# Two half-tile transposing loads, warm-ups that wait for no scatter, and row additions moved between GpSimd and VectorE, in a fused MoE and state-space block

## The chip, the cores and the metric

The kernel runs on 1 core of one Trainium2 chip. The metric is the device time of one execution in microseconds (us), lower is better; the profiled execution is one further run of the same program.

## What is computed

The input is x, 8 sequences of 512 tokens with 128 channels, float32. A mixture-of-experts feed-forward (FFN) stands on either side of a state-space mixer, each behind a layer norm and added back:

```python
x = x + 0.5 * ffn(layernorm(x))
x = x + mixer(layernorm(x))
x = x + 0.5 * ffn(layernorm(x))

# ffn: 8 experts, hidden size 512, the two best experts of each token
logits = h @ Wr.T + br
topk_vals, topk_idx = top_k(logits, 2); topk_w = softmax(topk_vals)
for e in range(8):
    cw = sum(topk_w * (topk_idx == e))
    out += cw[:, None] * (gelu(h @ W1[e].T + b1[e]) @ W2[e].T + b2[e])
ffn = layernorm(out + h) * ln_w + ln_b

# mixer
x1 = h @ w1.T + b;  c = silu(depthwise_conv(x1, 3 taps));  s = ssm(c)   # scan, 16 states
mixer = (s * silu(h @ v1.T + b)) @ w2.T + b
```

## The kernel before

The 4096 tokens form two groups g of 2048, each a tile of 128 partitions x 16 steps x 128 channels, handled by four "quads" k of 4 steps. The group's residual stream lies in `resid[:, g]`, its normed rows in `xn[:, g]`. The FFN comes in four runs r: runs 0 and 1 are the first FFN of groups 0 and 1, runs 2 and 3 the second; so there are two rounds of tiles with the mixer between them.

One run: TensorE (PE) turns the rows and makes router logits; VectorE (DVE) chooses two experts per token (`choose`), counts, and `ranks` on PE and `place_slots` on DVE give each token a slot in a list that is sorted by expert. GpSimd (POOL) then scatters the rows (split in two half-precision parts, high and low) into `slot_x` in DRAM by 32 indirect DMAs (L542). That list is cut into 20 tiles of 256 slots (the last has 128); each half of a tile, 128 rows, belongs to one expert. `load_tile` (L450) is issued on SyncE's queue (SP): one transposing DMA of 256 rows brings a tile into one of `RING` = 4 slots `tile_x`, behind a wait for `z_ready` of the tile four before it. PE makes the hidden layer (`hidden`, L930: 24 products of 128x128 per tile), ScalarE (ACT) applies GELU and rounds the high part (`gelu`, L696), DVE makes the low part (`split_hidden`, L1399), PE multiplies by the second weights (`result`, L948, 24 products, two tiles behind), DVE scales and adds the bias (`take_result`, L1409), SP stores to `slot_y` (`store_tile`, L458). `take_result` waits until the store that last used its half of `tile_y` (two tiles before) has landed. `result` of tile n waits until the result of tile n-2 was taken.

After a run, POOL gathers each token's two result rows by 32 indirect DMAs (`gather`, L547, behind `tile_out`, that is after the last store has landed). DVE adds them with their shares (`collect_pick`, L1508), measures (`measure`, bn_stats), finds scale and shift (`find_norm`), and the rows are normed by ACT or DVE (`apply_norm`), scaled by half the norm weight and added to `resid` (`scale_rows` and `add_rows` on DVE; `add_second_rows`, L586, on POOL for quads 0 to 2 of group 1).

SP's order in a round: four loads; then for i = 0..21 the load of tile i + 4 (for i of 16 to 19: tile i - 16 of the round's second run) and the store of tile i - 2. The second run's load of tile 4 stands behind the store of tile 19 of the first.

DVE's order in `tiles` (L1498): per tile `split_hidden`, then `take_result` of two tiles before. In the round's second run, the picks of the first run's quads are collected at fixed tiles (i = 6 and 8, 10 and 12, 14 and 16, 18); quad 3's second pick is collected behind the loop and ahead of the last two `take_result`.

The mixer on PE: `turn_normed`, `gate_product`, `conv`, `scan_inputs`, `output_product`, `finish_mixer` (L1062). In `finish_mixer` a product with the identity (`start_project`, L1037: two instructions on 512 columns) puts `resid` into the bank, `project` adds the output projection, and ACT copies the sum back to `resid` (`copy_mixed`, L725). PSUM has 8 banks that the small steps use in the fixed order of the list `aux`; `wait_all_emptied` (L912) waits until the last eight were read. `warm_up` (L887) issues float32 products of ones, two instructions each, that nothing reads. Before each round PE waits for `wait_all_emptied(("ranks", ..))` (emptied by `place_slots` at L1311) and for the first scatter, then issues 8 of them.

## Time and profile before

| | |
|---|---|
| time, median of 3 runs | 490.05 us (488.51 to 491.19) |
| profiled execution, its own time | 490.46 us |
| its span, first to last instruction | 488.7 us |
| PE busy in the span | 356.4 us (73%) |
| DVE busy | 381.1 us (78%) |
| ACT busy | 290.4 us (59%) |
| POOL busy | 291.5 us (60%) |
| mean granted TensorE clock | 0.841 |

The span stands for the whole but 1.8 us. Busy shares mix stages of different kinds: start up to 65 us, first round 68 to 184, mixer with its norms up to 317, second round 321 to 435, last gather and output from 435. What ends last has to be read stage by stage.

### The profile page before, as it was taken

To read this page: it belongs to the slowest core of one execution; us is meant where nothing else is said; L and a number is where in the kernel's file an instruction comes from. 1 tells how busy PE (TensorE), PEld (TensorE's weight loads), DVE (VectorE), ACT (ScalarE), POOL (GpSimd) and SP (SyncE) were. 2 spreads that over 40 slices of the span, in tenths; PEclk is the share of its full clock that TensorE was granted. 3 is DMA by queue.
4 is the path that set the end of the run, shared out by engine and by line. 5 is a ranking of instruction groups with operands and counts; after the bars stand their busy time and mean duration, and the time that the engine had idled before them with its cause. 6 is when DMAs were issued, how large, how long until landed. Compare 5 with 4: busy or idle time off the path is not lost. (4 is left out here: it accounts for less than half of the span.)

```text
span 488.7 us, 13048 instructions
## 1 busy us (share of the span) xinstructions
PE 356.4 (73%) x4683; PEld 336.3 (69%) x4683; DVE 381.1 (78%) x1081; ACT 290.4 (59%) x395; POOL 291.5 (60%) x297
## 2 busy tenths in 40 slices
PE   8790069999999950699985999399999999920000
PEld 8360068999899950699775997389999999910000
DVE  5998929999988979956888563848876689877776
ACT  4746718888788833442336834758888888814120
POOL 6177778770177855785140677468760478737771
PEclk9565569999999995699977999679999999985555
DMA  8954944664375631111000111255664487523321
GB/s 286 390 151 95 345 105 99 162 139 112 81 162 133 142 82 49 50 44 50 1 1 1 35 54 51 59 87 121 148 157 101 101 159 135 125 66 129 81 72 57
DMA packets 85888, 53.97 MB, mean 110 GB/s; under 512 B 56514, under 2 KB 77250, under 8 KB 85314
## 3 DMA queue, kind: packets, MB, share of 16 engines
q1 hardware_dynamic: 77636, 36.35, 27.9%
q0 software_dynamic: 8192, 16.79, 14.3%
q8 instruction: 40, 0.66, 0.6%
q14 instruction: 20, 0.16, 0.1%
HBM read 16.38 MB, written 26.25 MB: 87 GB/s over the span
## 5 line engine op out<-in xcount | busy, mean ns | idle before, releaser
L558 POOL DMA_INDIRECT stage<-slot_y,slots x128 | 140.3, 1096 | 92.3 <-issue 91.7
L542 POOL DMA_INDIRECT slot_x<-halves,slots x128 | 135.2, 1056 | 78.7 <-DVE halves L1258 39.9
L702 ACT ACTIVATE hid<-z_ps,scales 128x1024 f32<-128x1024 f32 x80 | 87.3, 1091 | 42.4 <-PE z_ps L945 34.2
L1404 DVE SCALAR_TENSOR_TENSOR split_buf<-hid,scales,split_buf 128x1024 f16<-128x1024 f32 x40 | 51.3, 1283 | 27.4 <-ACT split_buf L706 24.5
L1404 DVE SCALAR_TENSOR_TENSOR turned<-hid,scales,turned 128x1024 f16<-128x1024 f32 (+1 forms) x40 | 49.1, 1228 | 13.1 <-ACT turned L706 8.0
L943 PE MATMUL z_ps<-tile_x,W 128*128 128x128 f16 x320 | 57.5, 223 | 1.5 <-DMA tile_x<-slot_x 1.5
L960 PE MATMUL y_ps<-W,split_buf 128*128 x320 | 55.7, 219 | 2.5 <-DVE split_buf L1404 2.0
L944 PE MATMUL z_ps<-tile_x,W 128*128 128x128 f16 x320 | 57.4, 223 | 0.0
L945 PE MATMUL z_ps<-tile_x,W 128*128 128x128 f16 x320 | 57.3, 223 | 0.0
L960 PE MATMUL y_ps<-W,turned 128*128 x304 | 53.1, 219 | 5.1 <-DVE tile_y L1415 5.1
L962 PE MATMUL y_ps<-W,split_buf 128*128 x320 | 55.7, 219 | 0.0
L961 PE MATMUL y_ps<-W,split_buf 128*128 x320 | 55.7, 219 | 0.0
L962 PE MATMUL y_ps<-W,turned 128*128 x304 | 53.0, 219 | 0.0
L961 PE MATMUL y_ps<-W,turned 128*128 x304 | 53.0, 219 | 0.0
L706 ACT ACTIVATE split_buf<-hid,scales 128x1024 f16<-128x1024 f32 x40 | 45.9, 1148 | 3.6
L1415 DVE SCALAR_TENSOR_TENSOR tile_y<-y_ps,scales,vec 128x128 f32<-128x128 f32 x156 | 47.0, 343 | 0.3
L647 ACT ACTIVATE xn<-resid,shift,rstd 128x128 f32<-128x128 f32 (+1 forms) x80 | 32.3, 481 | 24.0 <-DVE shift L1229 24.0
L706 ACT ACTIVATE turned<-hid,scales 128x1024 f16<-128x1024 f32 (+1 forms) x40 | 44.2, 1106 | 3.6
L1513 DVE SCALAR_TENSOR_TENSOR xn<-stage,share,xn 128x128 f32<-128x128 f32 x96 | 27.2, 345 | 10.2 <-DMA stage<-slot_y,slots 9.9
L890 PE MATMUL y_ps<-ones 128*128 128x128 f32 x70 | 16.3, 429 | 24.9 <-DVEq L1663 18.6
L960 PEld LDWEIGHTS y_ps<-W,turned 128*128 128x128 f16 x304 | 29.7, 98 | 6.4 <-DVE tile_y L1415 6.1
L960 PEld LDWEIGHTS y_ps<-W,split_buf 128*128 128x128 f16 x320 | 31.3, 98 | 3.3 <-issue 1.4
(278 smaller groups left out, 1082.1 us busy)
## 6 DMA issues: line engine op xcount, KB each, us to landing
slot_y<-tile_y SPq DMA_DIRECT2D x76, 128.0 KB
slot_x<-tile_y SPq DMA_DIRECT2D x2, 2560.0 KB, 9.4
resid<-in_x SPq DMA_DIRECT2D x8, 256.0 KB, 9.8
stage<-in_W1T SPq DMA_DIRECT2D x1, 2048.0 KB, 14.1
stage<-in_W2T SPq DMA_DIRECT2D x1, 2048.0 KB, 18.3
slot_x<-halves,slots POOLq DMA_INDIRECT x128
stage<-slot_y,slots POOLq DMA_INDIRECT x128, 2.5
vec<-in_vectors SPq DMA_DIRECT2D x1, 1024.0 KB, 11.1
```

The lines of the kernel that those rows point to most:

```text
L542: pool.indirect_dma_start(out=slot_x[g], in_=halves[:, g, j, :], in_offset=None, out_offset=bass.IndirectOffsetOnAxis(ap=slots[:, g, k, j: ...
L558: pool.indirect_dma_start(out=stage[:, g, k, j, :], out_offset=None, in_=slot_y[g], in_offset=bass.IndirectOffsetOnAxis(ap=slots[:, g, k, ...
L702: nc.scalar.activation(hid[:, half, :, rows], z_ps[half][:, :, rows], ACT.Gelu, scale=INV1).then_inc(gelu_done, 1)
L706: nc.scalar.activation(hid_hi[tile.slot][:, :, rows], hid[:, half, :, rows], ACT.Copy, scale=SH).then_inc(hi_ready, 1)
L943: nc.tensor.matmul(z, w_hi, x_hi[:, at], start=True, stop=False)
L944: nc.tensor.matmul(z, w_hi, x_lo[:, at], start=False, stop=False)
L945: ins = nc.tensor.matmul(z, w_lo, x_hi[:, at], start=False, stop=True)
L960: nc.tensor.matmul(y, hid_hi[tile.slot][:, c, at], w_hi, start=(c == 0), stop=False)
L961: nc.tensor.matmul(y, hid_hi[tile.slot][:, c, at], w_lo, start=False, stop=False)
L962: ins = nc.tensor.matmul(y, hid_lo[tile.slot][:, c, at], w_hi, start=False, stop=(c == FC - 1))
L1404: nc.vector.scalar_tensor_tensor(hid_lo[tile.slot][:, :, rows], hid[:, half, :, rows], SH, hid_hi[tile.slot][:, :, rows], ALU.mult, ALU.su ...
L1415: ins = nc.vector.scalar_tensor_tensor(tile_y[:, half, s], y_ps[half][:, s * D:(s + 1) * D], INVY, b2_flat[:, bass.ds(e, D)], ALU.mult, AL ...
```

## The change

Five things are changed.

1. Each tile is loaded by two transposing DMAs of 128 rows (one for the last tile), each with its own semaphore per ring slot; PE waits for a half where it uses it. POOL's waits ahead of the second scatters count both.
2. Before each round PE no longer waits for the scatter. Round one: 18 warm-ups behind `wait_all_emptied(("ranks", 1))`. Round two: 12 warm-ups behind `wait_all_emptied(("logits", 3))`; `ranks(3)` is placed in a bank that no tile uses (`place`), so `place_slots` need not have read it.
3. In `tiles` on DVE both picks of the first run's quad 3 are collected behind the last two `take_result`.
4. Group 1's first FFN: POOL scales and adds all four quads; `apply_norm` of quad 2 goes from ACT to DVE, and DVE's `scale_rows` and `add_rows` of quad 3 go away.
5. Group 1's mixer: no `start_project`; DVE adds the projection from PSUM to `resid` (`add_mixed`) ahead of each `measure` of x3, and ACT's four `copy_mixed` go away.

```diff
-        tile_in = [sem(f"tile_in{k}") for k in range(RING)]
+        tile_in = [[sem(f"tile_in{k}_{s}") for s in range(2)] for k in range(RING)]
...
+        place = dict(aux_index)
+        place[("ranks", 3)] = -(-place[("ranks", 3)] // BANKS) * BANKS
+
         def bank(key):
-            return banks[aux_index[key] % BANKS]
+            return banks[place[key] % BANKS]
...
-        VECTOR_NORMED = [(("c", 0), 0), (("a", 0), 0), (("a", 0), 1), (("c", 1), 0), (("c", 1), 3), (("a", 1), 0), (("x", 2), 0)]
+        VECTOR_NORMED = [(("c", 0), 0), (("a", 0), 0), (("a", 0), 1), (("c", 1), 0), (("c", 1), 2), (("c", 1), 3), (("a", 1), 0), (("x", 2), 0)]
...
+        def half_loads(slot, s, tiles_done):
+
+            return sum(1 for n in range(slot, tiles_done, RING) if s < halves_of(n % TILES))
...
-                sp.dma_start_transpose(out=tile_x[tile.slot],
-                                       in_=slot_x[r % GROUPS][i * TILE:(i + 1) * TILE, :])\
-                    .then_inc(tile_in[tile.slot], 16)
+                for s in range(halves_of(i)):
+                    first = i * TILE + s * P
+                    sp.dma_start_transpose(out=tile_x[tile.slot][:, :, s * P:(s + 1) * P],
+                                           in_=slot_x[r % GROUPS][first:first + P, :])\
+                        .then_inc(tile_in[tile.slot][s], 16)
...
-            add_second_rows(1, 0, 1, 2)
+            add_second_rows(1, 0, 1, 2, 3)
...
-            apply_norm(("c", 1), 2)
             turn_rows(2, 2)
...
-            copy_mixed(1, 0)
             copy_turned("yT", 1, 3)
-            copy_mixed(1, 1)
-            copy_mixed(1, 2)
-            turn_rows(3, 0)
-            copy_mixed(1, 3)
-            for k in (1, 2, 3):
+            for k in range(QUADS):
                 turn_rows(3, k)
...
-                        if s == 0 and chunks[0] == 0:
-                            pe.wait_ge(tile_in[tile.slot], tile.slot_laps * 16 + 16)
-                            if n >= 2:
+                        if chunks[0] == 0:
+                            pe.wait_ge(tile_in[tile.slot][s], 16 * half_loads(tile.slot, s, n + 1))
+                            if n >= 2 and s == 0:
                                 pe.wait_ge(gelu_done, n - 1)
...
             def project(g, k):
                 key = ("o", g, k)
+                if g > 0:
+                    wait_bank(pe, key)
                 evicted(pe, "yT", g, [k])
                 for i in range(4):
                     ins = nc.tensor.matmul(bank(key)[:, i * D:(i + 1) * D], turned[:, 1 + 4 * k + i, :],
-                                           projT[:, 4, :], start=False, stop=(i == 3))
+                                           projT[:, 4, :], start=(g > 0), stop=(g > 0 or i == 3))
...
                 for k in (0, 1, 2):
-                    start_project(g, k)
+                    if g == 0:
+                        start_project(g, k)
...
-                start_project(g, 3)
+                if g == 0:
+                    start_project(g, 3)
...
             ranks(1)
+            wait_all_emptied(("ranks", 1))
+            warm_up(18)
             pe.wait_ge(weights_ready, 1)
-            wait_all_emptied(("ranks", 1))
-            pe.wait_ge(scattered[0], 16 * 2 * STEPS)
-            warm_up(8)
             tiles(0)
...
             ranks(3)
-            wait_all_emptied(("ranks", 3))
-            pe.wait_ge(scattered[0], 16 * 2 * STEPS * 2)
-            warm_up(8)
+            wait_all_emptied(("logits", 3))
+            warm_up(12)
             tiles(GROUPS)
...
-                    for quad in range(QUADS):
+                    for quad in range(QUADS - 1):
                         if i == 6 + 4 * quad:
                             collect_pick(r - 1, quad, 0)
...
-                collect_pick(first, QUADS - 1, 1)
                 for i in range(TILES - LAG, TILES):
                     n = (first + 1) * TILES + i
                     take_result(tile_at(n), owned[n])
+                collect(first, [QUADS - 1])
                 measure(("c", first), QUADS - 1)
...
+            def add_mixed(g, k):
+                key = ("o", g, k)
+                wait_unit(dve, key)
+                x_at = resid[:, g, 4 * k:4 * k + 4, :]
+                freed(nc.vector.tensor_tensor(x_at, x_at, bank(key).rearrange("p (j c) -> p j c", j=4), ALU.add), key)
+                wait_emptied(dve, key)
...
-            for k in range(QUADS):
-                measure(("x", 2), k)
+            measure(("x", 2), 0, 1)
+            apply_norm(("c", 1), 2)
+            measure(("x", 2), 2, 3)
             apply_norm(("c", 1), 3)
-            scale_rows(("c", 1), 3)
-            add_rows(1, 3)
-            measure(("a", 1), 3)
-            for k in (0, 1, 2):
+            for k in range(QUADS):
                 dve.wait_ge(rows_added, k + 1)
                 measure(("a", 1), k)
...
             for k in range(QUADS):
+                add_mixed(1, k)
                 measure(("x", 3), k)
```

## Rows read from the trace of the kernel before

**Rows 1.** Chain that ended last, two pieces: start us, us, what.

```profile
434.45 1.76 DMA slot_y<-tile_y
...
474.76 2.57 DMA stage<-slot_y,slots
```

**Rows 2.** Timeline, start of round one: start us, us, engine line, tiles, [idle before <-releaser].

```profile
61.99 0.16 DVE L1311 SCALAR_TENSOR_TENSOR start_f<-start_f,y_ps 128x8 f32<-128x8 f32 x1
...
64.83 3.75 PE L890 MATMUL y_ps<-ones 128*128 128x128 f32 x16 [3.88 <-DMA slot_x<-halves,slots]
68.37 0.31 PE L943 MATMUL z_ps<-tile_x,W 128*128 128x128 f16 x1
...
71.01 1.11 ACT L702 ACTIVATE hid<-z_ps,scales 128x1024 f32<-128x1024 f32 x1 [11.62 <-PE z_ps L945]
```

**Rows 3.** Windows: stretch, length, busy PE PEld DVE ACT POOL, then granted clock.

```profile
70.00:71.00 1.00, 1.00 (x16) 1.00 (x15) 0.00 (x0) 0.00 (x0) 0.95 (x1) 0.74 0.75 197
...
323.00:324.00 1.00, 1.00 (x19) 1.00 (x18) 0.00 (x0) 0.36 (x1) 0.69 (x2) 0.95 0.07 25
```

**Rows 4.** Timeline of PE and ACT, start of round two.

```profile
315.22 0.56 PE L882 MATMUL z_ps<-rank,before 128*128 128x8 f32 x2 [6.20 <-DVE rank L1293]
...
317.53 3.75 PE L890 MATMUL y_ps<-ones 128*128 128x128 f32 x16 [1.32 <-DVEq L314]
...
323.64 1.11 ACT L702 ACTIVATE hid<-z_ps,scales 128x1024 f32<-128x1024 f32 x1 [4.98 <-issue]
```

**Rows 5.** L454's transposing loads on SP: duration of the issue in ns, min/median/max.

```profile
L454 SPq DMA_TRANSPOSE tile_x<-slot_x x40: 1186/1219/2093, 64.7 to 412.9; - x40
```

**Rows 6.** Timeline of SP and PE, round two: two stores in turn, and the turn of the runs.

```profile
356.18 0.36 SPq L462 DMA_DIRECT2D slot_y<-tile_y  x1
...
358.86 0.36 SPq L462 DMA_DIRECT2D slot_y<-tile_y  x1
...
382.43 1.19 SPq L454 DMA_TRANSPOSE tile_x<-slot_x  x1
...
385.01 0.23 PE L943 MATMUL z_ps<-tile_x,W 128*128 128x128 f16 x1 [0.74 <-DMA tile_x<-slot_x]
```

**Rows 7.** Timeline of DVE, end of round one (first row) and of round two.

```profile
181.74 1.14 DVE L1513 SCALAR_TENSOR_TENSOR xn<-stage,share,xn 128x128 f32<-128x128 f32 x4 [2.40 <-DMA stage<-slot_y,slots]
...
429.28 1.13 DVE L1513 SCALAR_TENSOR_TENSOR xn<-stage,share,xn 128x128 f32<-128x128 f32 x4
...
432.54 1.14 DVE L1513 SCALAR_TENSOR_TENSOR xn<-stage,share,xn 128x128 f32<-128x128 f32 x4 [0.82 <-DMA stage<-slot_y,slots]
433.82 0.87 DVE L1415 SCALAR_TENSOR_TENSOR tile_y<-y_ps,scales,vec 128x128 f32<-128x128 f32 x3
```

**Rows 8.** Timeline of POOL, DVE and PE ahead of group 1's mixer.

```profile
244.64 1.27 POOL L593 TENSOR_TENSOR xn<-xn,vec 128x512 f32<-128x512 f32 x1
...
248.18 1.74 DVE L1530 TENSOR_TENSOR xn<-xn,vec 128x512 f32<-128x512 f32 x1
...
251.62 3.59 DVE L1187 BATCH_NORM_STATS2 st<-resid 128x6 f32<-128x128 f32 x16
...
260.43 1.97 PE L843 MATMUL z_ps<-ident,xn 128*128 128x128 f32 x8 [5.05 <-DVE xn L1240]
```

**Rows 9.** Timeline of PE and DVE, end of group 1's mixer.

```profile
294.33 1.02 PE L1041 MATMUL y_ps<-resid,ident 128*128 128x512 f32 x2
...
294.54 0.69 DVE L1625 TENSOR_TENSOR stage<-z_ps,halves 128x512 f32<-128x512 f32 x1 [1.09 <-PE z_ps L1027]
...
296.91 0.60 PE L843 MATMUL z_ps<-ident,stage 128*128 128x128 f32 x4
...
301.01 0.87 DVE L1187 BATCH_NORM_STATS2 st<-resid 128x6 f32<-128x128 f32 x4 [5.78 <-ACT resid L728]
303.27 2.68 DVE L1187 BATCH_NORM_STATS2 st<-resid 128x6 f32<-128x128 f32 x12 [1.39 <-ACT resid L728]
```

**Rows 10.** Timeline of DVE in the last gather, its second part.

```profile
459.79 1.14 DVE L1542 SCALAR_TENSOR_TENSOR xn<-stage,share,xn 128x128 f32<-128x128 f32 x4 [1.71 <-DMA stage<-slot_y,slots]
```

More of the change, by code:

```diff
@@ L292, in build @@
         aux_index = {key: n for n, key in enumerate(aux)}
+        place = dict(aux_index)
+        place[("ranks", 3)] = -(-place[("ranks", 3)] // BANKS) * BANKS
         def bank(key):
-            return banks[aux_index[key] % BANKS]
+            return banks[place[key] % BANKS]
         def wait_bank(pe, key):
-            n = aux_index[key]
+            n = place[key]
             if n >= BANKS:
@@ L306, in wait_emptied @@
         def wait_emptied(eng, key):
-            n = aux_index[key]
+            n = place[key]
             eng.wait_ge(aux_free[n % BANKS], n // BANKS + 1)
         def freed(ins, key):
-            ins.then_inc(aux_free[aux_index[key] % BANKS], 1)
+            ins.then_inc(aux_free[place[key] % BANKS], 1)
         def free_now(eng, key):
-            eng.sem_inc(aux_free[aux_index[key] % BANKS], 1)
+            eng.sem_inc(aux_free[place[key] % BANKS], 1)
         def evicted(eng, kind, index, quads):
@@ L322, in token_rows @@
             return ap[g * TOKENS:(g + 1) * TOKENS, :].rearrange("(p j) d -> p j d", p=P)
-        VECTOR_NORMED = [(("c", 0), 0), (("a", 0), 0), (("a", 0), 1), (("c", 1), 0), (("c", 1), 3), (("a", 1), 0), (("x", 2), 0)]
+        VECTOR_NORMED = [(("c", 0), 0), (("a", 0), 0), (("a", 0), 1), (("c", 1), 0), (("c", 1), 2), (("c", 1), 3), (("a", 1), 0), (("x", 2), 0)]
         SCALAR_NORMED = [(("x", 0), k) for k in range(QUADS)] + [(("x", 1), k) for k in range(QUADS)]
         SCALAR_NORMED += [(("c", 0), k) for k in (1, 2, 3)] + [(("a", 0), 2), (("a", 0), 3)]
-        SCALAR_NORMED += [(("c", 1), k) for k in (1, 2)] + [(("a", 1), k) for k in (1, 2, 3)]
+        SCALAR_NORMED += [(("c", 1), 1)] + [(("a", 1), k) for k in (1, 2, 3)]
         SCALAR_NORMED += [(("x", 2), k) for k in (1, 2, 3)] + [(("x", 3), k) for k in range(QUADS)]
@@ L535, in scatter @@
                     for slot in range(RING):
-                        pool.wait_ge(tile_in[slot], 16 * len(range(slot, TILES * (g + 1), RING)))
+                        for s in range(2):
+                            pool.wait_ge(tile_in[slot][s], 16 * half_loads(slot, s, TILES * (g + 1)))
                 pool.wait_ge(slots_ready, r + 1)
@@ L1183, in measure @@
                         dve.wait_ge(x_in[g][quad], 16)
-                    if key in (("x", 2), ("x", 3)):
+                    if key == ("x", 2):
                         wait_emptied(dve, ("o", g, quad))
@@ L1605, in add_out_bias @@
                                                w2b_bc.unsqueeze(1).to_broadcast([P, STEPS, D]), ALU.add))
-                dve.sem_inc(bias_added, 1)
+                if g == 0:
+                    dve.sem_inc(bias_added, 1)
             def scan_states(g, k):
@@ L1682, in _ @@
             apply_norm(("c", 1), 0)
+            measure(("x", 2), 0, 1)
+            apply_norm(("c", 1), 2)
+            measure(("x", 2), 2, 3)
+            apply_norm(("c", 1), 3)
             for k in range(QUADS):
-                measure(("x", 2), k)
-            apply_norm(("c", 1), 3)
-            scale_rows(("c", 1), 3)
-            add_rows(1, 3)
-            measure(("a", 1), 3)
-            for k in (0, 1, 2):
                 dve.wait_ge(rows_added, k + 1)
```

## The prediction

> **What bounds the kernel now.** I read the chain that ended last first. Its tail is POOL's last 32 gathers; it begins with the landing of the last result store, 1.76 us behind 434.45, and ends with a gather landing 2.57 us behind 474.76 [rows 1]. Nothing of the change lies behind that store but the order of two collects. So the question is how much earlier the last store is issued. Then I went back through the timeline, stage by stage, asking which wait ends last.
>
> In the rounds SP's stores come 2.68 us apart [rows 6]: 48 products at 0.056 us, PE at the high clock. That is 40 tiles per round, and nothing in the change makes this pace faster. What can move is (a) the start of each round, (b) the turn from a round's first run to its second, (c) the end of each round, (d) DVE's chain ahead of group 1's mixer, where PE sits 5.05 us for a normed quad [rows 8], (e) the end of that mixer, where DVE sits 5.78 us for ACT's copy [rows 9].
>
> **The change part by part** (minus is earlier; each term against the trace's own places).
>
> *Start of round one.* PE issues 8 warm-ups at 64.83 when the scatter has landed, starts tile 0 at 68.37, so 0.443 us per warm-up at the low clock, and ACT gets tile 0 at 71.01 [rows 2]. The clock was low until the middle of 70 to 71 (mean 0.74, so it rose near 70.5, 5.6 us behind the first warm-up) [rows 3]. After: the bank is read at 62.15 [rows 2]; warm-ups run from 62.3. If the clock again rises 5.6 us on, 12.4 of the 18 run by 67.9 and the other 5.6 take 0.22 us each: 69.1. Tile 0's 24 products at 0.056 us give 70.5 for ACT instead of 71.0: **-0.5**. Its first half, issued when the scatter has landed at 64.8, is there before that. Bounds -0.2 (rise half a microsecond later) to -0.9.
>
> *The two loads per tile.* SP pays 1.22 us per load now [rows 5]. A 128-row load is in no row; it lies between a plain store's 0.36 us [rows 6] and the full 1.22. Half the rows should cost the fixed part and half of the rest, 0.36 + 0.43 = 0.8; I take 0.8. Then SP spends 2 x 0.8 + 0.36 + three gaps of 0.04 = 2.1 of 2.68 us per tile: hidden, with a load issued three tiles (8 us) ahead of its use. What shows is the turn of the runs only: tile 4's load is issued at 382.43 behind the store of tile 19, and PE waits 0.74 us for its landing at 385.0 [rows 6], 2.58 us on, of which 1.19 is the issue. With halves the first lands 0.4 us earlier, the second 0.4 us later than the whole did, where PE wants it 0.67 us behind the first; the tile's end comes 0.3 earlier. Two rounds: **-0.6**; bounds -1.2 (issue 0.6) and +1.0 (issue 1.19, both halves).
>
> *End of round one.* DVE now waits 2.40 us for the last gathered rows of quad 3 [rows 7], then takes tiles 38 and 39. After, it takes them first, and the first pick (1.13 us) too fills that wait; behind the landing at 181.74 only the second pick (1.14) and the measure stand, no longer two results. That is **-0.9** for the norm chain into the mixer; POOL's gather for group 1 starts some 4 us earlier too, but its consumer has no wait on the path. Bounds -0.5 to -0.9.
>
> *DVE's chain ahead of group 1's mixer.* Quad 3's scale takes 1.74 us on DVE at 248.18, and the addition about as much; DVE starts its 16 bn_stats at 251.62 and ends at 255.2 [rows 8]. After: POOL's quads take 1.27 + 1.28 us each plus gaps, 2.6; quad 1 starts at 244.64 [rows 8], so without a break quads 1 to 3 are done at 247.3, 249.9 and 252.5. That asks for quad 2's norm from DVE by 247.3 and quad 3's by 249.9; DVE has them near 245.2 and 248.1 (1.1 us each, between the measures). DVE measures quads 0 to 2 meanwhile and quad 3 from 252.6 to 253.5. 255.2 less 253.5 is **-1.7**. From both sides: -1.9, and 0 if the engines slow each other (rival 2). ACT's lost norm is not on the path.
>
> *PE's clock there.* PE's first eight instructions at 260.43 take 1.97 us [rows 8] against 0.60 for four at high clock [rows 9]. Coming 1.7 us earlier behind its warm-ups it may find the clock still high. No row shows that gap; worth 0 to -1.6, I take **-0.3**.
>
> *End of the mixer.* Three identity products from 294.33 hold `turn_gated` until 296.91, though DVE's last gate is ready at 294.54 + 0.69 = 295.23 [rows 9]; they go: 1.6 us. From there the first projection ends 2.5 us on, at 297.8 instead of 299.4. DVE then does four times add and measure. The add has the shape of the gate product: 0.69, plus 0.87 and gaps, 1.64 each: 297.85 + 6.56 = 304.4 against the old end 303.27 + 2.68 = 305.95 [rows 9], so **-1.6**. PE's transposes wait on the adds but the last logits end near 306, before `choose` needs them. Bounds -1.0 to -1.7.
>
> *Start of round two.* Before: ranks at 315.22, a wait of 1.32 for `place_slots`, 8 warm-ups from 317.53, tile 0 at ACT at 323.64: 8.4 us [rows 4]; the clock rose near 323.1 [rows 3], 5.5 us behind the warm-ups' start. After: ranks 1.0, 12 warm-ups of 0.443 = 5.3, tile 0 at the high clock 1.4: 7.7. **-0.7**; 0 if the rise comes late, -1.0 if early. The data is no limit: what ended last before the old warm-ups was DVE's `place_slots`, not the scatter, and the new start lies behind both.
>
> *End of round two.* At 429.28 a collect (1.13) holds back the last `split_hidden` and `take_result`; at 432.54 another (1.14) waits for the gather, and the last results are taken at 433.82 + 0.87 = 434.7 [rows 7]. Without them tile 77 is taken at 430.5 and PE has tile 79 done near 431.6. But the last take waits for the store of tile 77 to land, 1.8 us (the 1.76 of [rows 1]): 432.3, and ends near 432.7. **-1.9** (-1.5 to -2.7 if that landing is quicker). POOL is free: its gather before has landed by 432.5 [rows 7]. The cost: DVE enters the tail 0.4 us later against a gather chain 1.9 us earlier, 2.3 us tighter. It waits 1.71 us in the second part [rows 10] and as much again in the third, so it is late once by 0.6 and recovers.
>
> **Sum.** 0.5 + 0.6 + 0.9 + 1.7 + 0.3 + 1.6 + 0.7 + 1.9 = 8.2 us. 490.46 - 8.2 = 482.3; the profiled execution is 0.4 us above the median of the runs, so **482.0**.
>
> **Rivals.**
> 1. *SP becomes the bound (the slower side).* Place: a tile's two issues and one store on SP. It decides at (2.68 - 0.36 - 0.12) / 2 = 1.10 us per half. If an issue costs its 1.19 whatever its rows, SP needs 2.86 us per tile: 0.18 over for the 16 loads behind the turn, 2.9, twice, and the turn itself loses 1.0 instead of winning 0.6: 482.0 + 7.4 = 489.4. Some issues last up to 2.09 us [rows 5]; at a mean of 1.3 per half SP needs 3.08, 0.4 over: the first run's 5.4 us of cover go in 13 tiles (1.2 lost), the second run loses 8; per round 9.2, in all 482.0 + 1.6 + 18.4 = **502**. For it: no row shows that halves are cheaper. Against: a plain transfer of 128 KB issues in 0.36, so most of 1.19 goes with what is transposed.
> 2. *POOL and DVE hold each other up.* DVE's scale took 1.74 us beside POOL's work [rows 8], a two-input operation. If DVE's norms (one input tensor) stretch likewise, by 1.5 us each, quad 3's reaches POOL past 250 and POOL's own steps grow: the term of 1.7 goes, **483.7**. The Trainium skill (GPSIMD Engine Reference, Key points) says that POOL shares its SBUF interfaces with VectorE and that VectorE instructions in a 2-port mode or with two SBUF inputs contend; by that rule the long scale is explained, and the DVE norms next to POOL would suffer if they run in such a mode. It also calls VectorE about twice as fast at elementwise work, by which moving quad 3 to POOL should lose; 1.27 against 1.74 in the rows says otherwise while both are busy.
> 3. *The clock does not follow the warm-ups*, or DVE does not catch up in the tail. The two starts give 0 (+1.2) and the tail gives back the 1.9: **485**.
>
> **How the numbers follow.** Forecast as summed 0.62; rival 2 0.10, rival 3 0.12; rival 1 in its mild form 0.09, in its hard form 0.07. Best ends together: 0.9 + 1.2 + 0.9 + 1.9 + 1.6 + 1.7 + 1.0 + 2.7 = 11.9, so 478.2. Worst ends together: 0.2 + 0.5 + 1.0 + 1.5 - 1.0 = 2.2, so 487.9. Both at once are rare; the runs shown before scatter by 1.3 us about their median. Range 477.5 to 487.5, which leaves out rival 1. What this kernel's measurement can tell from no change is about 0.5%, 2.5 us: faster is below 487.6. Faster 0.82, same 0.10, slower 0.08.
>
> **What would show it.** SP: the issue of a half near 0.8 us, stores still 2.68 apart. PE: warm-ups from 62.3 in round one; tile products with no wait on `tile_x` beyond 0.4 us; after `ranks(3)` no gap. POOL: four quads back to back. DVE: the last bn_stats of quad 3 within 1 us of POOL's end; adds of 0.69 us from PSUM; the last results taken ahead of the collects. ACT: tile 0 of round two some 5 to 6 us earlier than 323.6. The prediction is wrong if a half's issue exceeds 1.1 us, or if `split_hidden` or PE shows new waits inside the rounds.

## The result, and the profile after

| | before | after |
|---|---|---|
| median | 490.6 us (4 runs) | **545.57 us** (544.7 to 548.97, 4 runs) |
| ratio, 95% interval | | **1.1147** (1.111 to 1.1183) |
| profiled execution: own time, span | 490.46, 488.7 | 545.8, 543.8 |
| last take (`take_result`) of round one, from the first load on | 119.2 | 145.3 |
| first GELU of round two to its last take | 111.0 | 138.2 |

The forecast was 482.0 us, 477.5 to 487.5; the kernel became 11.5% slower. The two rounds grew by 26 and 27 us, everything else together by 1.8 us of the span (the first load came 1.05 us later, the stretch between the rounds is 0.3 us longer, the tail 0.5 us). The page of the kernel after, busy times (first) and the shares by engine of the chain that ended last (second):

```profile
PE 374.4 (69%) x4703; PEld 345.9 (64%) x4703; DVE 386.2 (71%) x1087; ACT 287.9 (53%) x387; POOL 295.2 (54%) x299
...
SPq 28%; PE 21%; DVE 21%; DMA 13%; issue 7%; POOL 6%; ACT 2%; DVEq 1%; POOLq 0%; ACTq 0%
```

28% of 543.8 us, 152 us of the chain, are SP's queue. The loads by duration (min/median/max ns), and SP's timeline, that answer to [rows 5] and [rows 6]:

```profile
L463 SPq DMA_TRANSPOSE tile_x<-slot_x x80: 1167/1247/2681, 65.8 to 471.2; - x80
...
110.46 2.46 SPq L463 DMA_TRANSPOSE decay<-slot_x  x2
112.97 1.04 SPq L471 DMA_DIRECT2D slot_y<-tile_y  x1
114.06 2.46 SPq L463 DMA_TRANSPOSE readout<-slot_x  x2
116.56 0.58 SPq L471 DMA_DIRECT2D slot_y<-tile_y  x1
117.18 2.46 SPq L463 DMA_TRANSPOSE tile_x<-slot_x  x2
```

A half costs what the whole did. The forecast took 0.8 us, the median is 1.25; two of them are 2.46. The store, 0.36 before, is 0.58 with SP never idle. So the quickest tile takes 2.46 + 0.05 + 0.58 + 0.04 = 3.13 us of SP, where PE needs 2.68. The waits of SP (first two rows) and of PE (us in total, times, longest) show who waits for whom now:

```profile
SPq L471 <- DVE tile_y L1421: 25.4, 25, 2.8
SPq L463 <- PE z_ps L949: 11.4, 11, 2.0
```

```profile
PE y_ps L964 <- DVE tile_y L1421: 24.7, 29, 2.5
PE z_ps L947 <- DMA tile_x<-slot_x: 11.8, 18, 1.9
PE z_ps L947 <- DMA decay<-slot_x: 5.2, 7, 1.4
```

PE waits in two ways for the same queue: for a tile that SP issued late, and, through DVE's takes, for a store that SP issued late. The second is the longer. The DMA engines themselves are no limit: from 80 to 180 us their busy share is 0.46, and 0.57 in the kernel before. SP itself hardly rests: some 20 of the 25.4 us in its first row are gaps in its timeline, nearly all at the turns of the runs and behind the last loads, and of the 11.4 us in its second row only 1 us is a gap, the rest lies inside of issues that lasted long. On DVE's timeline at the end of round one the last takes stand behind the landing of stores:

```profile
206.04 0.60 DVE L1421 SCALAR_TENSOR_TENSOR tile_y<-y_ps,scales,vec 128x128 f32<-128x128 f32 x2
207.45 0.61 DVE L1421 SCALAR_TENSOR_TENSOR tile_y<-y_ps,scales,vec 128x128 f32<-128x128 f32 x2 [0.81 <-DMA slot_y<-tile_y]
210.69 0.35 DVE L1421 SCALAR_TENSOR_TENSOR tile_y<-y_ps,scales,vec 128x128 f32<-128x128 f32 x1 [2.63 <-DMA slot_y<-tile_y]
210.96 2.31 DVE L1519 SCALAR_TENSOR_TENSOR xn<-stage,share,xn 128x128 f32<-128x128 f32 x8
```

### The profile page after: what moved, and what is told of

It reads as the page before. It is cut to its first block, busy times and chain, and to the rows that moved or that the text cites. A ratio compares the mean times of both kernels' runs of the same rounds, so it can differ in the third digit from the quotient of the medians.

```text
span 543.8 us, 13165 instructions
## 1 busy us (share of the span) xinstructions
PE 374.4 (69%) x4703; PEld 345.9 (64%) x4703; DVE 386.2 (71%) x1087; ACT 287.9 (53%) x387; POOL 295.2 (54%) x299
## 4 chain that ended last, share of the span: by engine, by line
SPq 28%; PE 21%; DVE 21%; DMA 13%; issue 7%; POOL 6%; ACT 2%; DVEq 1%; POOLq 0%; ACTq 0%
SPq L463 23%; DMA slot_y<-tile_y 9%; POOL stage L568 5%; SPq L471 4%; DVE st L1193 2%; DVE tile_y L1421 2%; DVE W L1402 2%; DVE xn L1246 2%; PE z_ps L847 1%; PE z_ps L901 1%; PE z_ps L947 1%; DVE xn L1519 1%; PE z_ps L949 1%; PE z_ps L948 1%; PE z_ps L1031 1%
## 5 line engine op out<-in xcount | busy, mean ns | idle before, releaser
L552 POOL DMA_INDIRECT slot_x<-halves,slots x128 | 137.1, 1071 | 73.2 <-issue 37.8
L947 PE MATMUL z_ps<-tile_x,W 128*128 128x128 f16 x320 | 59.0, 225 | 12.0 <-DMA tile_x<-slot_x 11.8
L964 PE MATMUL y_ps<-W,turned 128*128 x304 | 55.1, 224 | 16.7 <-DVE tile_y L1421 15.7
L964 PE MATMUL y_ps<-W,split_buf 128*128 x320 | 56.8, 222 | 10.2 <-DVE tile_y L1421 9.0
L948 PE MATMUL z_ps<-tile_x,W 128*128 128x128 f16 x320 | 58.8, 224 | 0.0
L949 PE MATMUL z_ps<-tile_x,W 128*128 128x128 f16 x320 | 58.7, 224 | 0.0
L965 PE MATMUL y_ps<-W,split_buf 128*128 x320 | 56.6, 221 | 0.0
L966 PE MATMUL y_ps<-W,split_buf 128*128 x320 | 56.6, 221 | 0.0
L966 PE MATMUL y_ps<-W,turned 128*128 x304 | 55.0, 224 | 0.0
L965 PE MATMUL y_ps<-W,turned 128*128 x304 | 54.9, 223 | 0.0
L716 ACT ACTIVATE turned<-hid,scales 128x1024 f16<-128x1024 f32 (+1 forms) x40 | 44.2, 1106 | 3.6
L947 PEld LDWEIGHTS z_ps<-tile_x,W 128*128 x320 | 32.3, 101 | 15.3 <-DMA tile_x<-slot_x 15.2
L894 PE MATMUL y_ps<-ones 128*128 128x128 f32 x98 | 20.0, 395 | 23.4 <-DVEq L1677 20.9
```

The lines of the kernel that those rows point to most:

```text
L552: pool.indirect_dma_start(out=slot_x[g], in_=halves[:, g, j, :], in_offset=None, out_offset=bass.IndirectOffsetOnAxis(ap=slots[:, g, k, j: ...
L716: nc.scalar.activation(hid_hi[tile.slot][:, :, rows], hid[:, half, :, rows], ACT.Copy, scale=SH).then_inc(hi_ready, 1)
L947: nc.tensor.matmul(z, w_hi, x_hi[:, at], start=True, stop=False)
L948: nc.tensor.matmul(z, w_hi, x_lo[:, at], start=False, stop=False)
L949: ins = nc.tensor.matmul(z, w_lo, x_hi[:, at], start=False, stop=True)
L964: nc.tensor.matmul(y, hid_hi[tile.slot][:, c, at], w_hi, start=(c == 0), stop=False)
```

## The experiments

The kernels ran in four groups, each beside the kernel before: e1 to e4, e5 to e8, e9 to e12, e13 to e15. Its medians there were 489.6, 489.6, 489.8 and 489.9 us, and ratios are to those.

### Is it the loads? Part 1 taken out, and part 1 alone

e1 loads whole tiles again (one semaphore per slot), all else as changed:

```diff
-                for s in range(halves_of(i)):
-                    first = i * TILE + s * P
-                    sp.dma_start_transpose(out=tile_x[tile.slot][:, :, s * P:(s + 1) * P],
-                                           in_=slot_x[r % GROUPS][first:first + P, :])\
-                        .then_inc(tile_in[tile.slot][s], 16)
+                sp.dma_start_transpose(out=tile_x[tile.slot],
+                                       in_=slot_x[r % GROUPS][i * TILE:(i + 1) * TILE, :])\
+                    .then_inc(tile_in[tile.slot], 16)
...
```

> The changed kernel with part 1 undone: each tile again by one transposing load of 256 rows with one semaphore; parts 2 to 5 as changed. Theory: the loss of 55 us is SP's queue, two issues of 1.25 us and a store per tile, so with whole loads it is all gone and the other parts show: in the changed kernel's own trace they gave about 0.5 less than nothing at round one's start, 0.7 at round two's start, 1.3 at the mixer's end, 0.3 ahead of it; with the two round ends as forecast (0.9 and 1.9) some 485 us. Rival (another part, such as the collects put last or the warm-ups, carries much of the loss): clearly above 490, up to 545.

Measured: 488.44 us, ratio 0.9979 (0.9953 to 1.0006). e2 is the kernel before with part 1 alone.

> The kernel before with part 1 alone: two transposing loads of 128 rows per tile. Theory (SP's queue alone): each round 26 us longer as in the changed kernel, so 540 to 550 us. Rival (the parts only together cost): well under 530.

Measured: 541.79 us, ratio 1.1056 (1.101 to 1.1103), and SP's queue leads its chain with 26%. So part 1 is the whole loss, some 52 to 57 us, and parts 2 to 5 together give at most 0.5% instead of the 7.6 us forecast.

### The number of transfers or their rows?

e3: the kernel before, each tile as two transfers of 256 rows x 128 columns.

```diff
+                for s in range(2):
+                    sp.dma_start_transpose(out=tile_x[tile.slot][:, s:s + 1, :],
+                                           in_=slot_x[r % GROUPS][i * TILE:(i + 1) * TILE, s * D:(s + 1) * D])\
+                        .then_inc(tile_in[tile.slot], 16)
...
```

> The kernel before with each tile loaded by two transposing loads of 256 rows x 128 columns (the high parts, then the low parts) in place of one of 256 rows x 256 columns. If an issue costs 1.2 us whatever it moves: 540 to 550 us, as with the halves by rows. If the price goes with the 128-column blocks and not with the rows: about 0.6 to 0.8 us per issue, SP under 2.68 us per tile, and 488 to 492 us.

Measured: 544.67 us, ratio 1.1123 (1.1082 to 1.1164). e4 prices the issue by itself, 24 transposing loads on SP between the rounds, each waited for:

> The kernel before with 24 extra transposing loads on SP into a free buffer between the rounds, each waited for: 3 each of 16, 64, 128, 192, 256 and 512 rows x 256 columns, then 256 and 128 rows x 128 columns. Nothing reads them; POOL's third scatter waits for them, so the time may grow by up to some 20 us. Theory (flat issue): 1.2 us on the queue for 16 to 256 rows. Rival (fixed part and a part by rows, the forecast's): 0.4 at 16 rows, 0.8 at 128, 1.2 at 256, 2.0 at 512. 512 rows says whether larger loads are cheaper by the row.

Measured: the kernel stays at 490.0 us. Duration of the issue (min/median/max ns), three each of 16, 128, 256 and 512 rows of 256 columns, then 128 rows of 128 columns:

```profile
L476 SPq DMA_TRANSPOSE split_buf<-slot_x x3: 1097/1112/1135, 186.6 to 191.3; - x3
...
L484 SPq DMA_TRANSPOSE split_buf<-slot_x x3: 1168/1168/1174, 202.3 to 208.7; - x3
...
L492 SPq DMA_TRANSPOSE split_buf<-slot_x x3: 1187/1189/1190, 218.6 to 223.8; - x3
L496 SPq DMA_TRANSPOSE split_buf<-slot_x x3: 1225/1226/1235, 227.0 to 233.9; - x3
...
L504 SPq DMA_TRANSPOSE split_buf<-slot_x x3: 1094/1102/1522, 243.8 to 248.4; - x3
```

From 4,096 to 131,072 elements the issue goes from 1.11 to 1.23 us. It is a price per transfer: 1.1 us and a tenth for the size.

### A queue that is full, or a price per transfer?

e5: halves for even tiles only.

```diff
+                if tile.slot % 2:
+                    sp.dma_start_transpose(out=tile_x[tile.slot],
+                                           in_=slot_x[r % GROUPS][i * TILE:(i + 1) * TILE, :])\
+                        .then_inc(tile_in[tile.slot][0], 16)
+                    return
                 for s in range(halves_of(i)):
...
```

> The changed kernel, but only tiles of even number are loaded in two halves; the odd ones in one load of 256 rows. Theory (SP's queue is the bound, an issue costs a flat 1.25 us, a back-to-back store 0.58): two tiles take 3 x 1.25 + 2 x 0.5 = 4.75 us of SP against 2 x 2.68 = 5.36 us of PE, so SP has slack again and the kernel takes 487.5 to 490 us, like the change with whole loads. Rival (each additional transfer costs the DMA engines or PE something of its own, whatever the queue): half of the 57 us stay, 515 to 518 us.

Measured: 502.52 us, ratio 1.0277 (1.0251 to 1.0302). **Neither theory**: not free, and a quarter of the loss for half of the transfers. SP's timeline there shows what the median hides:

```profile
113.63 0.58 SPq L476 DMA_DIRECT2D slot_y<-tile_y  x1
114.25 2.91 SPq L468 DMA_TRANSPOSE decay<-slot_x  x2
117.21 0.58 SPq L476 DMA_DIRECT2D slot_y<-tile_y  x1
117.83 1.19 SPq L462 DMA_TRANSPOSE readout<-slot_x  x1
119.06 0.58 SPq L476 DMA_DIRECT2D slot_y<-tile_y  x1
119.76 3.28 SPq L468 DMA_TRANSPOSE tile_x<-slot_x  x2
```

Two halves mostly take 2.46; here they take 2.91 and 3.28. One issue in seven or so, load or store, lasts 0.4 to 1.4 us longer than the others, in the kernel before too (the 2.09 us of [rows 5]). They come 5 to 10 us apart for the most part, and alike with and without a semaphore wait ahead of them (10 of 77 and 9 of 79 loads over 1.6 us in the kernel after). What makes them long isn't in the trace. Added up over SP's timeline of round one, a load costs 1.38 us on the mean and a store 0.62, with 0.045 us between two issues. Two tiles then need 3 x 1.38 + 2 x 0.62 + 5 x 0.045 = 5.6 us of SP, and 5.36 of PE. SP is the bound: the round lasted 123.0 us, 114.7 with whole loads (e1). SP's issues with their gaps fill 112 us of the 123; of the rest it waits 9 us for the last takes, when nothing is left to load. With all tiles halved (78 loads at 1.35, 40 stores at 0.61, 118 gaps) the issues fill 135 of 145.3 us. That is 3.4 us per tile, 0.7 more than PE needs, and over 80 tiles 56 us: the loss of 57.

e13 tests this with halves for every fourth tile, where four tiles need 5 x 1.38 + 4 x 0.62 + 9 x 0.045 = 9.8 us of SP and 10.7 of PE. The expectation on record has 0.80 for a store, more than the durations in these traces give; with 0.62 its sums of 105.6 and 121.5 us are 98 and 112. What decides is the need per tile and not the sum against the round.

> The changed kernel, but only every fourth tile is loaded in two halves. Theory (SP's queue is the bound, priced by its mean and not its median: 1.39 us per load, because every sixth issue or so takes 0.5 to 1.2 us more, 0.80 per store, 0.045 per gap): a round's 50 loads, 40 stores and their gaps take 105.6 us from the first load on, against 114.7 us that a round lasts with whole loads, so nothing is lost: 487 to 490 us. With every second tile the same sum gave 121.5 us, 7 above, and that is what was lost in the first round. Rival (each additional transfer costs its own 0.35 us, by the 14 us for 40 of them): 495 us.

Measured: 491.17 us, ratio 1.0012 (0.9979 to 1.0044), against 0.9979 with whole loads: 0.3% more, where a price per transfer asks for 1.4%. The time lies 1 us above the range of the theory and 4 us under the rival. The first round lasted 116.8 us, as it did in some kernels with whole loads (116.0 us in e6, 116.9 in e9), and SP waits through 24 us of it. So the queue costs little or nothing up to PE's pace, and in full above it; a loss of up to 0.6% against e1 isn't excluded.

### Why did parts 2 to 5 give so little?

Undone one at a time from e1: e6 undoes part 3 (first piece, with the first pick back at i = 18), e7 part 4 (second piece, with the steps of ACT and DVE that go with it), e8 both.

```diff
+                collect_pick(first, QUADS - 1, 1)
                 for i in range(TILES - LAG, TILES):
                     n = (first + 1) * TILES + i
                     take_result(tile_at(n), owned[n])
-                collect(first, [QUADS - 1])
...
-            add_second_rows(1, 0, 1, 2, 3)
+            add_second_rows(1, 0, 1, 2)
```

> The change with whole loads, and part 3 undone: the last quad's picks are collected where they were before. Theory (the takes wait for the landing of late stores, and the two collects then stand behind them, so part 3 gives nothing): 487.8 to 489.2 us, within 0.5 us of the change with whole loads. Rival (the prediction's terms, 0.9 and 1.9 us): 491.2 us, 2.8 us above it.

> The change with whole loads, and part 4 undone: POOL adds quads 0 to 2, DVE quad 3, ACT norms quad 2. Theory (DVE's norm is held to a third of its speed beside POOL, so that part 4 gives 0.3 us): 488.2 to 489.2 us, with group 1's mixer started within 0.5 us of where it is with part 4. Rival (the prediction's 1.7 us): 490.1 us.

> Parts 2 and 5 alone on the kernel before: warm-ups that wait for no scatter, and the projection added by DVE. Theory (only these two parts give anything, some 0.5 to 1 us at the rounds' starts and 1.3 to 1.9 us at the mixer's end): 487.5 to 488.5 us, 1.5 to 2.5 us under the kernel before and no slower than the change with whole loads. Rival (parts 3 and 4 give what the prediction said): 2.8 + 1.7 = 4.5 us above the change with whole loads, 492.9 us.

Measured: e6 487.44 us, 0.9975 (0.9954 to 0.9996); e7 488.99, 0.9992 (0.9968 to 1.0017); e8 488.5, 0.9965 (0.9941 to 0.999). None differs from e1 by more than the intervals. The rival sums of 491.2 for e6 and 492.9 for e8 are excluded; that of e7, 490.1, isn't by its time. It is by the profiles: from PE's first work behind the first round's norm to its first for group 1's mixer it is 61.3 and 61.2 us with part 4 (e1, e6) and 61.8 and 61.6 without (e7, e8), 0.3 to 0.7 us and not 1.7. **Parts 3 and 4 give nothing that the time shows; parts 2 and 5 hold what the change is worth**, 0.1 to 0.6%. No run takes these two apart.

Part 3 is seen on DVE's timeline of e1, end of round one:

```profile
178.18 0.60 DVE L1414 SCALAR_TENSOR_TENSOR tile_y<-y_ps,scales,vec 128x128 f32<-128x128 f32 x2
180.13 0.61 DVE L1414 SCALAR_TENSOR_TENSOR tile_y<-y_ps,scales,vec 128x128 f32<-128x128 f32 x2 [1.34 <-DMA slot_y<-tile_y]
181.37 0.35 DVE L1414 SCALAR_TENSOR_TENSOR tile_y<-y_ps,scales,vec 128x128 f32<-128x128 f32 x1 [0.64 <-DMA slot_y<-tile_y]
181.64 2.31 DVE L1512 SCALAR_TENSOR_TENSOR xn<-stage,share,xn 128x128 f32<-128x128 f32 x8
183.98 0.87 DVE L1186 BATCH_NORM_STATS2 st<-xn 128x6 f32<-128x128 f32 x4
```

The takes wait for stores that are under way, and when they are through, both picks (2.31 us) stand ahead of bn_stats. Counted from the first GELU, the last take ends at 110.1 us here and at 111.5 with part 3 undone (e6), but from there to PE's first work behind this norm it is 17.6 us and not 15.0. Together that is 127.7 us in e1 and e7, and 126.4 and 126.6 in e6 and e8: part 3 gains nothing in round one and seems to cost 1.2 us. More can't be said, since profiles of unchanged code differ as much there: 127.9 us in the kernel before, 126.4 in e4 and 126.7 in e12.

Part 4 on the timelines of DVE and POOL (kernel after):

```profile
272.96 0.87 DVE L1193 BATCH_NORM_STATS2 st<-resid 128x6 f32<-128x128 f32 x4 [0.43 <-ACT resid L738]
273.87 3.61 DVE L1246 TENSOR_SCALAR xn<-xn,rstd,shift 128x128 f32<-128x128 f32 x4
277.40 1.64 DVE L1193 BATCH_NORM_STATS2 st<-resid 128x6 f32<-128x128 f32 x8
279.07 1.96 DVE L1246 TENSOR_SCALAR xn<-xn,rstd,shift 128x128 f32<-128x128 f32 x4
```

```profile
277.56 1.27 POOL L603 TENSOR_TENSOR xn<-xn,vec 128x512 f32<-128x512 f32 x1 [0.42 <-DVE xn L1246]
...
281.11 1.27 POOL L603 TENSOR_TENSOR xn<-xn,vec 128x512 f32<-128x512 f32 x1 [0.93 <-DVE xn L1246]
```

Quad 2's four norms take 3.61 us instead of 1.1 and quad 3's 1.96, POOL waits for them twice, and each of its own steps still takes 1.27. e12 measures this by itself, behind the last output of the kernel before:

> The kernel before, and behind its last output work without a reader: VectorE runs four kinds of operation, each once alone and once beside eight two-input operations of 128x512 on POOL. Theory (POOL holds VectorE back, not the other way round): a norm of 128x128 takes 0.28 us alone and 0.5 to 0.9 beside POOL, the two-input operation of 128x512 some 0.7 alone and 1.7 beside POOL, while POOL's own stays at 1.27 us; bn_stats (one input) 0.22 in both or stretched likewise; the addition with one input in PSUM 0.69 in both. Rival (the long norms in the change came from something else): no kind changes by more than 10 per cent beside POOL. The additional work makes the whole some 60 us longer.

Measured: the whole took 554.47 us, 65 more. DVE's timeline, each kind first alone, then beside POOL, and below it POOL's:

```profile
487.73 1.36 DVE L1742 TENSOR_SCALAR hid<-stage,rstd,shift 128x128 f32<-128x128 f32 x5
489.25 11.35 DVE L1747 TENSOR_SCALAR hid<-stage,rstd,shift 128x128 f32<-128x128 f32 x12 [0.15 <-DVE hid L1742]
500.63 3.95 DVE L1752 TENSOR_TENSOR hid<-stage 128x512 f32<-128x512 f32 x6
504.73 10.14 DVE L1757 TENSOR_TENSOR hid<-stage 128x512 f32<-128x512 f32 x6
517.36 2.42 DVE L1762 BATCH_NORM_STATS2 st<-stage 128x6 f32<-128x128 f32 x12 [2.50 <-POOLq L623]
519.93 2.42 DVE L1767 BATCH_NORM_STATS2 st<-stage 128x6 f32<-128x128 f32 x12
530.25 3.92 DVE L1772 TENSOR_TENSOR hid<-stage,y_ps 128x512 f32<-128x512 f32 x6 [7.89 <-POOLq L623]
534.32 3.92 DVE L1777 TENSOR_TENSOR hid<-stage,y_ps 128x512 f32<-128x512 f32 x6
```

```profile
489.33 10.16 POOL L620 TENSOR_TENSOR hid<-stage 128x512 f32<-128x512 f32 x8 [11.72 <-DVEq L1744]
504.72 12.49 POOL L620 TENSOR_TENSOR hid<-stage 128x512 f32<-128x512 f32 x8 [5.23 <-DVEq L1754]
519.92 10.16 POOL L620 TENSOR_TENSOR hid<-stage 128x512 f32<-128x512 f32 x8 [2.71 <-DVEq L1764]
534.30 10.19 POOL L620 TENSOR_TENSOR hid<-stage 128x512 f32<-128x512 f32 x8 [4.22 <-DVEq L1774]
```

Two of these rows mix work beside the other engine with work behind its end. Of the twelve norms from 489.25 on, eight ran beside POOL and four behind its end at 499.49; of POOL's eight steps from 504.72 on, the first and the last took 1.26 us. Shorter windows take the inner part alone, DVE's eight norms and four of POOL's steps:

```profile
489.25 10.32 DVE L1747 TENSOR_SCALAR hid<-stage,rstd,shift 128x128 f32<-128x128 f32 x8 [0.15 <-DVE hid L1742]
```

```profile
507.73 6.60 POOL L620 TENSOR_TENSOR hid<-stage 128x512 f32<-128x512 f32 x4
```

A norm takes 0.27 us alone and 1.28 beside POOL, which is POOL's own pace: each of the eight ends 0.08 us behind the end of one of POOL's instructions, so one norm gets through for each of them. The operation with two inputs in SBUF takes 0.66 alone and 1.69 beside POOL. bn_stats (0.20) and the addition with one input in PSUM (0.65) don't change at all. POOL's step is 1.27 beside the norms and 1.65 beside the two-input operation, so that the two engines then go at one pace. The theory holds in its direction; the norms are stretched more than its 0.5 to 0.9 us, and that POOL's own step never changes holds beside norms only.

### Where the gain can be had

PE's wait at the turn. e9 is e6 with the second run's loads of tiles 4 and 5 issued ahead of the first run's last two stores:

```diff
+                for m in range(GROUPS * TILES + LAG):
+                    if m + RING < GROUPS * TILES:
+                        load_tile(first + (m + RING) // TILES, (m + RING) % TILES)
+                    if m >= LAG:
+                        store_tile(first + (m - LAG) // TILES, (m - LAG) % TILES)
```

> The change with whole loads and without part 3, and SP's order carried through the turn of the runs: the second run's load of tile 4 is issued ahead of the store of tile 18 and that of tile 5 ahead of the store of tile 19. Theory (at the turn PE waits 0.7 to 2.5 us for a load that stands behind two stores): the wait on tile_x at the turn goes in both rounds, 1.5 to 3 us, so 484.5 to 486 us. Rival (the turn is hidden by what comes behind it): 487.4 us, no change.

Measured: 488.0 us, 0.9968 (0.9942 to 0.9994). PE's waits for `tile_x`, 3.8 us in e6, are gone, and the time isn't. e10 and e11 give DVE a third buffer for results (1 KB of `states`, which rests in the rounds), with and without part 3:

```diff
-                if n >= 2:
-                    dve.wait_ge(tile_out[half], tile.half_laps * 16)
+                if n >= YS:
+                    dve.wait_ge(tile_out[n % YS], n // YS * 16)
```

> The change with whole loads and part 3, and a third buffer for results, so that a take waits for the store three tiles back, not two. Theory (part 3 gave nothing because the last takes stood behind the landing of the stores, 2.2 to 2.4 us behind a take): the last takes of each round come without a wait on slot_y, and with the collects behind them the kernel gains 0.9 to 1.9 us per round over the same without part 3: 484.5 to 486 us. Rival (the two collects behind the last takes cost what they save ahead of them): no faster than the run without part 3.

> As the run before, with the third buffer for results, but part 3 undone. Theory: 487 to 488 us, like the change with whole loads and without part 3, since the collects hold the last takes longer than the stores do. Rival: the buffer alone gives 1 us or more.

Measured: e10 486.34 us, 0.9943 (0.9912 to 0.9975); e11 487.38, 0.9952 (0.9921 to 0.9982). The two aren't told apart. Part 3 may gain with the buffer what it lacks without (e1 to e10: 0.9979 to 0.9943), but these intervals overlap too, so it isn't shown. In e11 DVE waits for gathered rows in place of the stores:

```profile
181.95 1.14 DVE L1514 SCALAR_TENSOR_TENSOR xn<-stage,share,xn 128x128 f32<-128x128 f32 x4 [0.77 <-DMA stage<-slot_y,slots]
183.23 0.61 DVE L1416 SCALAR_TENSOR_TENSOR states<-y_ps,scales,vec 128x128 f32<-128x128 f32 x2
```

With part 3 undone the last takes stand behind that landing whatever PE has gained at the turn. If this reading is right, turn, buffer and part 3 belong together. e14 is e10 with e9's order; e15 collects, in round one only, the first pick ahead of the last two takes:

```diff
+                if first == 0:
+                    collect_pick(first, QUADS - 1, 0)
                 for i in range(TILES - LAG, TILES):
                     n = (first + 1) * TILES + i
                     take_result(tile_at(n), owned[n])
-                collect(first, [QUADS - 1])
+                if first == 0:
+                    collect_pick(first, QUADS - 1, 1)
+                else:
+                    collect(first, [QUADS - 1])
```

> The change with whole loads, part 3, the third buffer for results, and SP's order carried through the turn. Theory (with part 3 undone the time saved at the turn went into a longer wait for the last gathered rows; with part 3 and the third buffer the last takes follow PE, so it should now show in round two): the wait on tile_x at the turn goes, and the kernel takes 0.8 to 1.6 us less than the run with part 3 and the third buffer, 484.7 to 485.5 us. Rival (a few tenths of PE's waits are given back elsewhere): 486.3 us.

> As the run before, but at the end of round one the first pick of the last quad is collected ahead of the last two results and only the second behind them. Theory (in round one the norm chain, not the last store, sets what follows; with part 3 both picks, 2.3 us, stand behind the last take, with this order one of them): bn_stats of the last quad start 0.7 us earlier against the last products than with part 3, so 484 to 485 us. Rival (the last takes come 0.6 us later and cost as much): as the run before.

Measured: e14 484.56 us, 0.9882 (0.9844 to 0.9919); **e15 483.02 us, 0.9831 (0.9797 to 0.9864)**. The turn that gave nothing in e9 takes the ratio from 0.9943 to 0.9882 here (the intervals overlap by a hair), and the profiles agree: round two, first GELU to last take, is 107.5 us, 109.8 in e10 and 111.0 before. e15 is 1.4 to 2.0% faster than the kernel before. That it beats e14 isn't shown: the intervals overlap, and its profiled span is 481.3 us against 480.5. In both, DVE waits about 1 us for the landing of the last gathered rows ahead of the second pick, so round one's end is POOL's now.

## Why the prediction was wrong

**The step that failed** is "half the rows should cost the fixed part and half of the rest, 0.36 + 0.43 = 0.8; I take 0.8". It took a plain store's issue as the fixed part of a transposing load, and so put "hidden" for what two issues and a store cost in each tile. e4 shows that almost all of a transposing issue is fixed: 1.17 us for 128 rows, 1.19 for 256; in the rounds a half took 1.25 in the median and 1.35 on the mean. The decision point was computed rightly, 1.10 us per half, and rival 1 named the mechanism, its place and its sign. But both its prices were too low. "A flat 1.19" left out that the store goes from 0.36 to 0.58 once SP never rests; and the hard form, 3.08 us per tile (1.3 per half, 0.36 for the store), stands against 1.35, 0.61 and 3.4 us. It had SP 0.4 us per tile over PE's pace, where it was 0.7, and spared most of the first run by a cover of 5.4 us. It gave 502, the kernel took 545.6. And a rival for which the prediction itself wrote "no row shows that halves are cheaper" got 0.16. Its counter-argument, that "most of 1.19 goes with what is transposed", had no row either.

What the range should have done: the unknown cost had bounds of 0.36 and 1.22, the second was above the decision point, so the range had to reach at least to the hard rival. The term's own upper bound, +1.0 at an issue of 1.19 us, counted the turn alone, though at the same 1.19 rival 1 has SP over PE's pace in every tile.

The other terms, forecast and measured between the same events, over the profiles of e1 and e6 to e11 against the kernel before and e4 (one profile of each kernel):

| term | forecast | measured |
|---|---|---|
| start of round one, first load to first GELU | -0.5 | -1.0 to -1.8 (6.0, 6.3 to 4.5, 5.0; but e12, unchanged there, had 5.5) |
| end of round one, part 3 | -0.9 | no gain; +1.2 against part 3 undone, no more than unchanged code scatters |
| DVE's chain ahead of group 1's mixer | -1.7 | -0.3 to -1.0 (61.6 to 61.3, 60.6; e7 and e8 lack this part) |
| PE's clock there | -0.3 | 0 in most (1.97 us again); -0.2 in e1 (1.74), -0.6 in e11 (1.40) |
| end of the mixer | -1.6 | -1.3 to -2.1 (45.5, 45.6 to 44.2, 43.5) |
| start of round two, first product of `ranks` to first GELU | -0.7 | -0.4 to -1.8 (8.4 to 8.0, 6.6; but e4, unchanged there, had 7.4) |
| end of round two, part 3 | -1.9 | not seen (e1 against e6 +1.0 us in all) |

*Start of round one.* Mechanism right. In the kernel after, the granted clock (before the two last columns) rises 4 us behind the first warm-up at 62.14, not 5.6:

```profile
64.00:66.00 2.00, 2.00 (x11) 2.00 (x11) 0.92 (x2) 0.00 (x0) 1.44 (x2) 0.50 0.11 37
66.00:68.00 2.00, 2.00 (x19) 2.00 (x19) 0.00 (x0) 0.00 (x0) 1.65 (x2) 0.95 0.34 98
```

0.50 is 1.2 GHz, and nearly all of the second stretch is at 2.4 GHz. Tile 0 then starts when its data lands, so what ended last was the scatter, whose landing moved by 2.6 us from run to run (first load at 64.7 before, 67.3 in e4, with the same order of work). A gain of this size disappears in that.

*End of both rounds.* The forecast counted one pick behind the landing and had the takes out of the way by then. In e1 the last take of round one ends 110.1 us behind the first GELU; in e6, where DVE waits for them, the last rows land at 109.3. So in e1 both picks stand behind the take. The wait of 2.40 us from which the term was read [rows 7] belonged to that one execution besides. e4, with the same code there, waited 0.78 and e12 0.74 us, and a first pick of 1.13 doesn't fit into that:

```profile
182.57 1.14 DVE L1556 SCALAR_TENSOR_TENSOR xn<-stage,share,xn 128x128 f32<-128x128 f32 x4 [0.78 <-DMA stage<-slot_y,slots]
```

From a take to the landing of its store the forecast had 1.8 us; it is 2.6 here (178.78 to 181.37), since the store's issue lies between.

*DVE's chain.* Rival 2 came true, with a chance of 0.10: its sum said that the term of 1.7 goes, and 0.3 to 1.0 is left. What it had wrong are the size, 1.5 us more for four norms where quad 2's took 2.5 more and quad 3's 0.9, and that POOL's own steps grow: beside norms they stay at 1.27 us. By the rule of the Trainium skill that the prediction quoted (GPSIMD Engine Reference, Key points) operations with two SBUF inputs or in a 2-port mode contend; e12 agrees for the two-input one, 0.66 to 1.69 us. The Trainium skill (VectorE: DVE Perf Modes, Mode 2×_2P) adds that a one-input operation on float32 may use both read ports and that PSUM has one; e12 agrees in its numbers, since the norm from SBUF goes from 0.27 to 1.28 and the addition that reads PSUM doesn't move. Which mode the norm ran in, the trace doesn't show.

*End of the mixer.* As forecast, by the adds from PSUM of 0.69 us, four times add and measure 1.63 us apart. Nothing held them, but POOL did no arithmetic beside them either, in the kernel after only scatters of 0.96 us each.

*Rival 3* (the tail gives back what round two wins) didn't come: from the last take to the end it is 54.4 us with part 3 (e1, e10), 54.0 without (e6, e9, e11) and 54.0 before. Round two had won nothing in e1, so the test is e14: its round two is 3.5 us shorter than before, and its tail took 53.8 us.

**What stays open**: why one issue in seven on SP is long; how parts 2 and 5 share their gain; and 1 to 2 us by which the medians of e1 and e8 gain less than the sum of the terms above (some 2 to 3 us), which is within the intervals.

## What to carry to other kernels

Before splitting a transfer, price its issue from a row of the same kind of transfer, assume it flat until a row shows otherwise, and add up the whole queue per unit of work with mean durations, not medians: here a load of 1.38, a store of 0.61 and two gaps of 0.045 take 2.08 us of 2.68 once SP never rests, so there was room for 0.4 of a further issue in each tile: a quarter fits (e13), a half doesn't (e5). The store has to be priced back to back, not at its 0.36 us after a pause. Where several waits end close together (stores, gathered rows, PE), removing one shows nothing until the others go too; judge such parts together. Before moving work to POOL, look at what DVE runs beside it: beside POOL's two-input operation, bn_stats and an addition with one input in PSUM kept their time, norms from SBUF and two-input operations didn't.

## What was unexpected of the hardware

- A transposing load's issue costs SP 1.11 us for 16 rows and 1.23 us for 512; larger loads are nearly free on the queue.
- A store's issue takes 0.36 us after a pause of SP and 0.58 right behind another issue, and one issue in seven takes 0.4 to 1.4 us more.
- VectorE's one-input norm runs almost five times slower beside POOL (0.27 to 1.28 us, one norm for each POOL instruction) while POOL keeps its 1.27 us; bn_stats, one input from SBUF as well, isn't touched.
